# Low parts of the embedding tables subtracted from SBUF instead of from a PSUM copy of the high parts

### Which function is being tuned?

```python
# 2048 samples, 26 tables of 1000 to 125000 rows x 128, fp32
e = jnp.stack([tbl_f[ids[:, f]] for f in range(26)], axis=1)
all_vecs = jnp.concatenate([dense[:, None, :], e], axis=1)            # 2048 x 27 x 128
inter = jnp.einsum('bnd,bmd->bnm', all_vecs, all_vecs)[:, rows, cols]   # upper triangle, 351 pairs
h = jnp.concatenate([dense, inter, dense], axis=1)                    # 607 features
h = jnp.maximum(h @ W_top1 + b_top1, 0.0)                             # 512
h = jnp.maximum(h @ W_top2 + b_top2, 0.0)                             # 256
y = h @ W_top3
```

### What does the change do?

VectorE subtracts all blocks of a table in one instruction whose two inputs, `tab_raw` and `tab_hi`, are both in SBUF. It waits for ScalarE's rounding. The identity matmuls into `ps_m`, the fp32r identity that ScalarE made for them, and their two semaphores are gone.

```diff
-        ident_r = sb("ident_r", [P, P], F32R)
...
-            def hi_to_psum(q):
-
-                pe.wait_ge(hot_hi_ready, q + 1)
-                if q > 0:
-                    pe.wait_ge(hot_lo_ready, q)
-                for b in range(2):
-                    last = nc.tensor.matmul(ps_m[0:KP, b, :], ident_r[0:KP, 0:KP],
-                                            tab_hi[0:KP, K0[q] + 4 * b:K0[q] + 4 * b + 4, :], start=True, stop=True)
-                last.then_inc(hi_in_psum, 1)
...
             pe.wait_ge(ident_ready, 1)
-            pe.wait_ge(ident_r_ready, 1)
-            hi_to_psum(0)
...
                     if s in pieces:
-                        c, q, part = pieces[s]
-                        if T == 0 and part == 0 and q + 1 < HOT[0]:
-                            hi_to_psum(q + 1)
-                        hot_piece(c, q, part)
+                        hot_piece(*pieces[s])
...
-                    if T == LATE_PERIOD and s - 1 in LATE_AT:
-                        hi_to_psum(LATE_AT[s - 1])
...
             hot_hi(0)
-            act.wait_ge(ident_ready, 1)
-            nc.scalar.copy(ident_r[:, :], ident[:, :]).then_inc(ident_r_ready, 1)
...
             def hot_lo(q):
-
-                dve.wait_ge(hi_in_psum, q + 1)
-                first, rest = slice(K0[q], K0[q] + 8), slice(K0[q] + 8, K0[q] + KT[q])
-                last = nc.vector.tensor_tensor(tab_lo[0:KP, first, :].rearrange("p k d -> p (k d)"),
-                                               tab_raw[0:KP, first, :].rearrange("p k d -> p (k d)"),
-                                               ps_m[0:KP, :, :].rearrange("p b n -> p (b n)"), ALU.subtract)
-                if KT[q] > 8:
-                    last = nc.vector.tensor_tensor(tab_lo[0:KP, rest, :], tab_raw[0:KP, rest, :],
-                                                   tab_hi[0:KP, rest, :], ALU.subtract)
-                last.then_inc(hot_lo_ready, 1)
+                dve.wait_ge(hot_hi_ready, q + 1)
+                nc.vector.tensor_tensor(table(tab_lo, q), table(tab_raw, q), table(tab_hi, q),
+                                        ALU.subtract).then_inc(hot_lo_ready, 1)
```

More of the change, by code:

```diff
@@ L229, in dlrm_kernel @@
         hot_lo_ready = sem("hot_lo_ready")
-        ident_r_ready = sem("ident_r_ready")
-        hi_in_psum = sem("hi_in_psum")
         wd_ready = sem("wd_ready")
```

### Where does the old version spend its time?

The page is one execution under the profiler, slowest core; times in us unless marked ns, Lnnn a source line. Parts: engine busy times, 40 slices in busy tenths (PEclk is TensorE's granted clock), DMA queues, the critical chain, the costliest instruction groups (busy, mean ns, idle before and its releaser), DMA issues.

```text
span 384.2 us, 14269 instructions
## 1 busy us (share of the span) xinstructions
PE 347.4 (90%) x6379; PEld 327.9 (85%) x6379; DVE 245.8 (64%) x288; ACT 164.6 (43%) x330; POOL 250.1 (65%) x270
## 2 busy tenths in 40 slices
PE   1475799959999999999999899999999999996988
PEld 0475688958999999999999799999999999986987
DVE  4556959994867778577858486668757794422210
ACT  2323464562435443454346343544445334644211
POOL 5777477777777777777777777677767776730000
PEclk9979999996999999999999999999999999999975
DMA  7984968462634445363636253545435353321200
GB/s 192 254 183 102 247 196 239 114 141 66 174 85 124 119 127 126 108 136 102 146 98 143 69 157 97 129 112 136 118 101 141 109 134 93 79 83 19 64 1 0
DMA packets 50366, 46.70 MB, mean 122 GB/s; under 512 B 30641, under 2 KB 42176, under 8 KB 50306
## 3 DMA queue, kind: packets, MB, share of 16 engines
q1 hardware_dynamic: 38624, 21.21, 22.0%
q0 software_dynamic: 8384, 17.19, 18.2%
q10 hardware_dynamic: 3298, 7.40, 7.1%
HBM read 38.68 MB, written 7.09 MB: 119 GB/s over the span
## 4 chain that ended last, share of the span: by engine, by line
PE 85%; DVE 4%; DMA 4%; ACT 3%; issue 2%; SPq 1%; ACTq 0%
PE ps_hot L418 40%; PE ps_g L456 13%; PE ps_xt L439 8%; PE ps_m L461 6%; PE ps_m L462 6%; PE ps_m L463 6%; DMA dense_x<-dense_t 4%; DVE onehot L745 2%; PE ps_m L429 1%; ACT tab_hi L673 1%; PE ps_hot L461 1%; PE ps_hot L463 1%; PE ps_hot L462 1%; ACT X L598 1%; PE ps_m L495 1%
## 5 line engine op out<-in xcount | busy, mean ns | idle before, releaser
L400 POOL DMA_INDIRECT rows<-tbl,idx_sb x262 | 249.2, 951 | 89.3 <-issue 77.5
L745 DVE TENSOR_TENSOR onehot<-ids_b,ps_row 125x1024 fp32r<-125x1024 int32 (+1 forms) x175 | 195.5, 1153 | 33.7 <-PE ps_hot L418 26.2
L418 PE MATMUL ps_hot<-onehot,tab_hi 125*128 125x256 f32 x658 | 115.5, 296 | 2.0 <-DVE onehot L745 2.0
L418 PE MATMUL ps_hot<-onehot,tab_lo 125*128 125x256 f32 x658 | 108.7, 285 | 0.0
L418 PEld LDWEIGHTS ps_hot<-onehot,tab_hi 125*128 125x128 f32 x658 | 93.0, 194 | 4.6 <-DVE onehot L745 2.4
L418 PEld LDWEIGHTS ps_hot<-onehot,tab_lo 125*128 125x128 f32 x658 | 92.7, 194 | 0.0
L608 ACT COPY X<-ps_xt 128x512 f32<-128x512 f32 (+1 forms) x66 | 44.1, 668 | 48.4 <-PE ps_xt L439 48.1
L456 PE MATMUL ps_g<-X 128*27 128x27 f32 x3968 | 54.3, 194 | 9.8 <-issue 3.7
L456 PEld LDWEIGHTS ps_g<-X 128*27 128x27 f32 x3968 | 44.6, 106 | 21.3 <-issue 5.4
L598 ACT COPY X<-ps_hot 128x256 f32<-128x256 f32 x77 | 53.5, 694 | 14.5 <-PE ps_hot L418 13.8
L615 ACT COPY G<-ps_g 128x216 f32<-128x216 f32 x62 | 21.1, 340 | 75.4 <-PE ps_g L456 74.1
(11 more groups left out here) (70 smaller groups left out, 247.2 us busy)
## 6 DMA issues: line engine op xcount, KB each, us to landing
ids_b<-ids_rows SPq DMA_DIRECT2D x77, 128.0 KB
z_dram<-G SPq DMA_DIRECT2D x16, 432.0 KB, 2.7
rows<-tbl,idx_sb POOLq DMA_INDIRECT x262
tab_raw<-tbl ACTq DMA_DIRECT2D x7, 448.0 KB
z_raw<-z_dram SPq DMA_DIRECT2D x47, 52.0 KB
tab_raw<-tbl ACTq DMA_DIRECT2D x3, 560.0 KB
dense_x<-dense_t SPq DMA_DIRECT2D x8, 128.0 KB
w_raw<-w_pairs ACTq DMA_DIRECT2D x3, 256.0 KB, 3.5
```

The lines of the kernel that those rows point to most:

```text
L400: pool.indirect_dma_start(rows[:, k % RS, i, :], None, cold_tables[q], bass.IndirectOffsetOnAxis(ap=idx_sb[:, T, q - Q0:q - Q0 + 1], axis= ...
L418: last = nc.tensor.matmul(acc, w[0:KP, K0[q] + k, :], onehot[0:KP, n % OH, k - k0, :], start=(k == 0 and w is tab_hi), stop=(k == KT[q] - ...
L745: nc.vector.tensor_tensor(onehot[0:KP, n % OH, 0:k1 - k0, :], ids_b[0:KP, tn % IDS:tn % IDS + 1, :].broadcast_to([KP, k1 - k0, CHUNK]), ps ...
```

### How long did it take before?

| | before |
|---|---|
| median of 3 runs | 388.09 us |
| profiled execution, time / span | 385.96 / 384.2 us |
| granted clock of TensorE, mean | 0.963 |
| busy: PE / VectorE / ScalarE / GpSimd | 347.4 / 245.8 / 164.6 / 250.1 us |
| copy to PSUM, L429, matmuls x20 | 8.7 us busy, 20.0 us idle before them |
| one-hot, L745, x175 | 195.5 us busy, mean 1153 ns |
| gathers, L400, x262 | 249.2 us busy, mean 951 ns, 89.3 us idle before them (77.5 "issue") |
| chain that ended last | PE 85%, DVE 4%, DMA 4%, ACT 3% |

### What happened to the run time?

The kernel now needs 0.53% less time.

The kernel after takes 385.84 us (median of 20 runs, 383.78 to 389.36) against 388.37 us before (20 runs, 386.11 to 394.02): ratio 0.9947, 95% interval 0.9922 to 0.9971, 2.5 us faster by the medians. Ratios and intervals here are computed separately, from the fast runs alone (those within 1.5% of the kernel's fastest), and differ a little from the quotients of the medians. What the traces show well is where time moved inside the kernel.

The account below looks back on a forecast made before the run. TensorE was taken to bound the whole span, but in the first two periods a ring of ScalarE, TensorE and VectorE did. -5.9 - 1.2 - 2 + 1 = -8.1 us gave 380.0 us, range 376 to 385.

Parts of the forecast that it names:

- Period 0 gains 5.9 us from a shorter interval and 1.2 us from an earlier start: Period 0, table splits: four tables at 3.6 instead of 5.1 us gain 5.9 us; the first starts 1.2 us sooner.
- without the copy VectorE's own work sets the pace: Period 0: two one-hots of 1.17 us and a subtraction of 1.21 us make 3.6 us per table on VectorE.
- Period 1 gives some 2 us more: Period 1: handshakes of tables 7 to 9 gain some 2 us more.
- the three gaining terms: Gains of 5.9 us and 1.2 us in period 0 and some 2 us in period 1.
- The subtraction itself hardly changes: VectorE's subtraction: 1.21 us for 1024 elements against 1.22, and 1.48 us for 1280 in place of 1.22 plus 0.42.
- The holds may be 6 us, but the gathers had waited 5.5 us for TensorE anyway, so only 1 us comes back: GpSimd gathers: ten delays of up to 0.6 us on average, 6 us; earlier waits of 5.5 us leave 1 us lost.
- The way to the other side: Each subtraction delays a gather 1.2 us, 12 us in all; TensorE waits in periods 1 to 3: 391 us; slower 0.05.

### Why was the prediction wrong?

It said 380.0 us (376 to 385), and 385.84 us was measured. The direction was right, and the gain of 2.5 us was a third of the 8.1 us forecast.

**The main cause.** VectorE's subtraction with both inputs in SBUF holds the gather of table rows that starts inside it until it has ended. Nine of ten subtractions did so, for 7.9 us in all, and TensorE then waited 10.9 us for gathered rows where it had waited 0.9 us. With the second input in PSUM (zeros in place of the high parts) and nothing else of the schedule changed, the gathers were not held, TensorE waited 3.0 us, nearly all of it for the first batch, and the kernel took 379.71 us on a chip where the kernel after took 385.84: the holds cost 6.1 us, or 4.8 us by the ratios to the kernel before. Without them, removing TensorE's copy from the chain gains 10.0 us (389.67 to 379.71; 8.8 us by the ratio), and the new operand gives more than half of that back.

**Period 0 gains 5.9 us from a shorter interval and 1.2 us from an earlier start: right in sum.** VectorE's interval per table fell from 5.1 us to 3.40 us (3.6 forecast), which over four tables is 6.7 us, and the first of these splits started 0.8 us sooner (20.81 to 20.03 us). The last table of period 0 was evicted 7.6 us sooner. The mechanism behind it, that without the copy VectorE's own work sets the pace, is what the timeline shows: VectorE was busy for 19.97 of the 20 us from 20 to 40 us.

**Period 1 gives some 2 us more: not seen.** In the profiled kernel with the second input in PSUM, which has no holds, the lead over the kernel before was 7.4 us at the last table of period 0 and 7.1 us at the last of the second chunk (77.27 against 84.32 us), so it did not grow in between. Its whole gain by runs, 10.0 us by the medians and 8.8 by the ratio, is near the 9.1 us of the three gaining terms; where the rest of it comes from was not traced.

**The subtraction itself hardly changes: right.** 1220 and 1489 ns measured, 1.21 and 1.48 us forecast from the rows of shorter shapes.

**The holds may be 6 us, but the gathers had waited 5.5 us for TensorE anyway, so only 1 us comes back: this step failed.** What came back was 4.8 to 6.1 us. The size of the holds was a little low: each lasted 0.88 us on average, not 0.6. The real error is that the slack, GpSimd's idle time that was to absorb the holds, was counted in the old schedule. GpSimd had waited those 5.5 us because period 0 was slow. With the copy gone and no holds at all (second input in PSUM) it waited only 0.6 us, so the gain itself uses up the slack, and next to nothing was left to absorb the holds. The kernel with both inputs in SBUF but the copy kept shows the other half: held for 5.6 us, it took 388.93 us against 389.67 (ratio 0.9987, 0.9947 to 1.0026). There the slack still existed: GpSimd's waits for TensorE fell from 5.5 to 1.3 us, and the last tables of period 0 and of the second chunk were evicted within 0.01 us of the times before. Holds of this kind have no cost that can be told from noise in the slow schedule and cost 4.8 to 6.1 us in the fast one.

**The way to the other side**, that every subtraction holds a gather back by its full 1.2 us, 12 us in all, and TensorE waits for rows and loses clock (391 us), was the right mechanism, though its time was too high. Holds of 7.9 us, waits for rows of 10.9 us and a granted clock of 0.50 right after the longest wait are that path two thirds of the way. The waits came by 60 us, and the mean clock over the span did not fall (0.962 against 0.963). It was named as a side case and deserved a place in the sum.

The Trainium skill, SBUF — State Buffer, section Who interferes with whom, states that a VectorE instruction with two SBUF inputs contends with a GpSimd instruction that reads SBUF, through a read interface that they share. The trace agrees: a gather, which reads its indices from SBUF, took 1.84 us inside such a subtraction and 0.94 us inside one with an input in PSUM. The same section says that issue order decides who blocks. Here it holds for a subtraction that comes first; one that started 0.11 us after a gather took 1.23 us and the gather 0.94 us, so neither held the other, and the measurement decides.

**What stays open.** How much of the 6.1 us is waiting and how much is lost clock was not separated; TensorE waited 9.2 us longer for rows with the holds than without (12.2 against 3.0), so not all of the waiting reaches the end. The kernel with the second input in PSUM also multiplies other numbers, the raw table as low part; whether that matters to its time was not tested.

### What carries over to other kernels?

When a change speeds up one stage, count the slack of a neighbouring engine in the new schedule: the part of the gain that ends its idle time is the same microseconds that were to absorb its added cost. An instruction that moves from one PSUM input to two SBUF inputs keeps its own length, and its cost has to be looked for on GpSimd, in the gathers that start inside it. Where a gather feeds the critical engine soon, leave one operand in PSUM if that needs no new link in the chain. Cutting the instruction into parts back to back, which keeps the result, took 383.01 us against 385.84 for the whole ones on the same chip; other work between the parts might free more gathers, but no run tried it.

### What did the runs show of the hardware?

- A gather that starts inside a VectorE subtraction with two SBUF inputs ends 0.81 to 0.82 us after the subtraction, wherever in it the gather started (0.19 us in: 1.84 us long; 0.93 us in: 1.37 us long). One that started 0.11 us ahead of a subtraction was not lengthened (0.94 us).
- Cutting such an instruction into parts back to back frees the gather only sometimes: of ten trains of four or five instructions, six let the first gather through (0.94 to 1.18 us) and three held it to the end of the train (1.80 to 2.06 us).
- The subtraction runs at the same speed with its second input in PSUM or in SBUF: 1215 against 1220 ns for 1024 elements, 1487 against 1489 ns for 1280.
- After a stretch of 5 us in which TensorE was busy for 1.50 us, its granted clock was 0.50 in the next one; in the kernel before, after 1.25 of 5 us, it was 0.54.
